# Moving work between the turns of a field-interaction tower: VectorE slots, gathers, and a prologue with early matmuls

### What is the reference?

```python
def _cin_layer(X0, Xi, W, b):          # X0 (512, 39, 16)
    H = W.shape[0]                     # 128
    Wr = W.reshape(H, F0_, Fi)
    return jnp.einsum('hjk,bjd,bkd->bhd', Wr, X0, Xi) + b[None, :, None]
...
for W, b in Ws:                        # layers 0, 1, 2
    Xi = _cin_layer(X0, Xi, W, b)
    res.append(Xi.sum(axis=2))         # only the sum over d leaves a layer
z = jnp.concatenate(res, axis=1)
...
h = jnp.maximum(h @ W_top1 + b_top1, 0.0)   # h = [z, dense_ctx]
h = jnp.maximum(h @ W_top2 + b_top2, 0.0)
y = h @ W_top3
```

### Which lines change?

Slot kinds go from one pattern for all tiles to a table by tile: each tile of the bodies has four D slots in place of three (the last body has that in every other tile). The skipped banks move from 8.5, 17.5, 26.5, 35.5 to 4.5, 14.5, 24.5, 34.5, and the eviction x1 stands 0.4 slots earlier. In the first body the gathers move from places 3 to 16.5 to places 13 to 34, and the pair products behind them. In the prologue the load `emb_t` is issued ahead of `xa` and `xb`, five matmuls whose result nobody reads run before the first layer, the transposes run before the first layer, and ScalarE copies their result before the eviction x1.

```diff
-KIND = "AVDVVDVVDV"
-NV = NS - KIND.count("D")
+KINDS = ["AVDVVDVDVD"] * TG
+KINDS_LAST = ["AVDVVDVDVD", "AVDVVDVVDV"] * 2
...
-MIDDLE = dict(m=[1.4 + 4.6 * c for c in range(NCH)], x1=(30, 31), o=[21, 30, 40, 50], e=24.5,
-              n=[8.5, 17.5, 26.5, 35.5], g=[3 + 1.5 * i for i in range(QF)], p=[20 + 2.2 * c for c in range(NCH)],
-              q=[], r=[12.5, 22.5, 32.5, 42.5])
-FIRST = dict(MIDDLE, m=[9 + 3.2 * c for c in range(NCH)], q=[0.1 * c for c in range(NCH)])
-LAST = dict(MIDDLE, o=[21, 30, 38, 50])
+MIDDLE = dict(m=[1.4 + 4.6 * c for c in range(NCH)], x1=(29.6, 30.6), o=[21, 30, 40, 50], e=24.5,
+              n=[4.5, 14.5, 24.5, 34.5], g=[3 + 1.5 * i for i in range(QF)], p=[20 + 2.2 * c for c in range(NCH)],
+              q=[], r=[12.5, 22.5, 32.5, 42.5], kinds=KINDS)
+FIRST = dict(MIDDLE, m=[9 + 3.2 * c for c in range(NCH)], q=[0.1 * c for c in range(NCH)],
+             g=[13, 15, 17, 19, 23, 25, 27, 29, 33, 34], p=[35 + 0.5 * c for c in range(NCH)])
+LAST = dict(MIDDLE, o=[21, 30, 38, 50], kinds=KINDS_LAST)
...
+                sp.dma_start(emb_t[0:NF, par, :],
+                             bass.AP(xt.tensor, g * GC + 19 * B * D, [[B * D, NF], [1, GC]])).then_inc(s_embt[par], 16)
                 sp.dma_start(xa[0:PP, par, :], rows_at(19, 0)).then_inc(s_ab[par][0], 16)
                 for c in range(NCH):
                     sp.dma_start(xb[0:PP, par, c, :], rows_at(XBASE[c], 1)).then_inc(s_ab[par][c], 16)
-                sp.dma_start(emb_t[0:NF, par, :],
-                             bass.AP(xt.tensor, g * GC + 19 * B * D, [[B * D, NF], [1, GC]])).then_inc(s_embt[par], 16)
...
             pe.wait_ge(s_const, 7 * 16)
             pe.wait_ge(s_w0sum, 1)
+
+            pe.wait_ge(s_w1hi, 6)
+            for i in range(5):
+                nc.tensor.matmul(y[i], ident[:, :], w1_raw[:, 0:512], start=True, stop=True)
+            transposes(0, 0, y[YB - 1])
             for c in range(NCH):
                 first_layer(0, 0, c)
-            transposes(0, 0, y[YB - 1])
...
+            fields_out(0, 0, y[YB - 1])
             x1_out(0, 0)
-            fields_out(0, 0, y[YB - 1])
```

More of the change, by code:

```diff
@@ L73, in chain_order @@
         for k in range(1, NS):
-            steps.append((t * NS + k + (LAG_V if KIND[k] == "V" else 0.2), (KIND[k], t, k)))
+            kind = at["kinds"][t][k]
+            steps.append((t * NS + k + (LAG_V if kind == "V" else 0.2), (kind, t, k)))
     return steps
@@ L85, in act_order @@
 def act_order(at):
-    steps = [(t * NS + k, (KIND[k], t, k)) for t in range(TG) for k in range(NS) if KIND[k] != "D"]
+    steps = [(t * NS + k, (at["kinds"][t][k], t, k)) for t in range(TG) for k in range(NS)
+             if at["kinds"][t][k] != "D"]
     steps += [(at["e"] + 0.5, ("E", 0, 0)), (at["x1"][0], ("X", 0, 0))]
@@ L162, in chained, with kind_of, scaled @@
     return n if isinstance(body, int) and body == 0 else count(body, CHAINS, n - LATE)
-SCALED_AT = {(t, k): t * NV + k + 1 - KIND[:k + 1].count("D") for t in range(TG) for k in range(NS)}
+SCALED = TG * NS - sum(kinds.count("D") for kinds in KINDS)
+def kind_of(g, t, k):
+    return (KINDS_LAST if body_of(g) == "last" else KINDS)[t][k]
+def scaled(g, t, k):
+    kinds = "".join(KINDS_LAST if body_of(g) == "last" else KINDS)[:t * NS + k + 1]
+    return count(g, SCALED, len(kinds) - kinds.count("D"))
 def count(g, per_group, within):
@@ L426, in free_after @@
                     t, k = divmod(a, NS)
-                    if KIND[k] == "A":
-                        pe.wait_ge(s_scaled, count(of, TG * NV, SCALED_AT[t, k]))
+                    if kind_of(of, t, k) == "A":
+                        pe.wait_ge(s_scaled, scaled(of, t, k))
                     else:
-                        pe.wait_ge(s_chain, chained(of, (KIND[k], t, k)))
+                        pe.wait_ge(s_chain, chained(of, (kind_of(of, t, k), t, k)))
                 elif kind == "E":
@@ L576, in fields_out @@
                     act.wait_ge(s_embd, count(g, 16 * TB, -16 * TB))
-                    act.wait_ge(s_scaled, count(g, TG * NV, -TG * NV))
+                    act.wait_ge(s_scaled, count(g, SCALED, -SCALED))
                     act.wait_ge(s_chain, chained(g - 2, tile_chain(g - 2, TG - 1)[-1]))
@@ L597, in scale @@
                 act.wait_ge(s_y, count(g, SG, t * NS + k + 1))
-                to = acc[:, t % 2, :] if KIND[k] == "A" else ps
-                if KIND[k] == "A":
+                to = acc[:, t % 2, :] if kind_of(g, t, k) == "A" else ps
+                if kind_of(g, t, k) == "A":
                     of, of_t = (g, t - 2) if t >= 2 else (g - 1, t + 2)
@@ L704, in add @@
                 prev = previous(g, ("V", t, k))
-                dve.wait_ge(s_scaled, count(g, TG * NV, SCALED_AT[t, k]))
+                dve.wait_ge(s_scaled, scaled(g, t, k))
                 if prev is not None:
```

### What does the profiler show before the change?

The page is one execution under the profiler, slowest core; times in us unless marked ns, Lnnn a source line. Parts: engine busy times, 40 slices in busy tenths (PEclk is TensorE's granted clock), DMA queues, the critical chain, the costliest instruction groups (busy, mean ns, idle before and its releaser), DMA issues.

```text
span 687.7 us, 11824 instructions
## 1 busy us (share of the span) xinstructions
PE 640.1 (93%) x2492; PEld 454.0 (66%) x2492; DVE 529.6 (77%) x1233; ACT 524.9 (76%) x1881; POOL 403.1 (59%) x490
## 2 busy tenths in 40 slices
PE   0396999999999999999999999999999999998998
PEld 0154677777777777777777777777777777765563
DVE  2654788888888978888888888888888788886641
ACT  0364888788888888898888888888888888996641
POOL 6787667585848484858576676858482621112320
PEclk9998999999999999999999999999999999999999
DMA  6555131314040403131221314130404000600000
GB/s 219 129 132 130 39 95 13 121 13 122 8 125 6 126 5 105 26 83 50 50 83 29 103 13 120 13 119 9 123 8 125 2 5 0 234 1 0 1 1 0
DMA packets 66835, 44.53 MB, mean 65 GB/s; under 512 B 47457, under 2 KB 50401, under 8 KB 66546
## 3 DMA queue, kind: packets, MB, share of 16 engines
q1 hardware_dynamic: 61682, 42.85, 21.3%
q0 software_dynamic: 5120, 1.32, 2.7%
HBM read 40.89 MB, written 1.94 MB: 62 GB/s over the span
## 4 chain that ended last, share of the span: by engine, by line
PE 60%; issue 18%; DVE 8%; POOL 8%; ACT 4%; DMA 1%; SPq 1%; DVEq 0%; POOLq 0%; ACTq 0%
PE y L469 13%; PE y L470 12%; PE y L471 12%; PE ps_x L456 12%; DVE acc L708 4%; DVE acc L699 4%; POOL xb L665 2%; PE y L477 2%; PE y L539 2%; POOL halves L784 2%; POOL rows L770 2%; ACT y L606 1%; ACT acc L606 1%; PE y L520 1%; POOL fold L788 1%
## 5 line engine op out<-in xcount | busy, mean ns | idle before, releaser
L606 ACT ACTIVATE y<-y,embs 128x128 f32<-128x128 f32 x1472 | 398.7, 387 | 60.5 <-PE y L471 58.4
L708 DVE TENSOR_TENSOR acc<-y,acc 128x512 f32<-128x512 f32 (+1 forms) x384 | 256.2, 669 | 78.7 <-ACT y L606 61.9
L469 PE MATMUL y<-w_hi,x_hi 128*128 128x512 f32 (+1 forms) x640 | 299.9, 469 | 7.9 <-DVE acc L699 6.5
L470 PE MATMUL y<-w_lo,x_hi 128*128 128x512 f32 (+1 forms) x640 | 247.8, 387 | 0.0
L471 PE MATMUL y<-w_hi,x_lo 128*128 128x512 f32 (+1 forms) x640 | 246.8, 386 | 0.0
L699 DVE SCALAR_TENSOR_TENSOR acc<-y,embs,acc 128x128 f32<-128x128 f32 x768 | 216.4, 344 | 14.2 <-PE y L471 2.6
L770 POOL DMA_INDIRECT rows<-in_table,idx x160 | 153.2, 958 | 55.9 <-issue 42.4
L469 PEld LDWEIGHTS y<-w_hi,x_hi 128*128 128x128 f32 x640 | 120.4, 188 | 70.3 <-issue 17.9
L470 PEld LDWEIGHTS y<-w_lo,x_hi 128*128 128x128 f32 x640 | 120.8, 189 | 41.8 <-issue 21.9
L784 POOL TENSOR_TENSOR halves<-acc 128x256 f32<-128x256 f32 x64 | 47.0, 734 | 169.5 <-DVE acc L708 169.1
L456 PE MATMUL ps_x<-xb,w0s 117*128 117x512 f32 x224 | 116.9, 608 | 28.9 <-DVE xb L665 28.9
(11 more groups left out here) (57 smaller groups left out, 207.5 us busy)
## 6 DMA issues: line engine op xcount, KB each, us to landing
xb<-xt SPq DMA_DIRECT2D x112, 234.0 KB
xa<-xt SPq DMA_DIRECT2D x16, 234.0 KB
rows<-in_table,idx POOLq DMA_INDIRECT x160, 2.4
outer<-in_w SPq DMA_DIRECT2D x1, 2496.0 KB, 11.7
xb<-in_w SPq DMA_DIRECT2D x1, 2496.0 KB, 9.6
embd<-embs SPq DMA_DIRECT2D x128, 10.0 KB, 1.8
xt<-rows SPq DMA_DIRECT2D x80, 20.0 KB, 1.6
emb_t<-xt SPq DMA_DIRECT2D x16, 78.0 KB
```

Of the source, the lines that this page charges most:

```text
L469: nc.tensor.matmul(o[:, 0:n], hi, w_hi[:, c], start=True, stop=False)
L470: nc.tensor.matmul(o[:, 0:n], hi, w_lo[:, c], start=False, stop=False)
L606: last = nc.scalar.mul(to[:, c], ps[:, c], embs[:, par, t, f:f + 1])
L708: nc.vector.tensor_tensor(a[:, 0:n], ps[:, 0:n], a[:, 0:n], ALU.add).then_inc(s_chain, 1)
```

### How fast was the old version?

| | before |
|---|---|
| median of 3 runs | 694.28 us (692.86 to 694.95) |
| the profiled execution's own time | 689.61 us |
| its span in the trace | 687.7 us |
| granted TensorE clock, mean | 0.993 |
| TensorE (PE) busy | 640.1 us, 93% |
| VectorE (DVE) busy | 529.6 us, 77% |
| ScalarE (ACT) busy | 524.9 us, 76% |
| GpSimd (POOL) busy | 403.1 us, 59% |

### What was predicted before the run?

TensorE was taken to bound the kernel in all three places of the change, so its waits count: 694.3 - 7.5 (first body) - 7 (middle bodies) - 1 (prologue) = 678.8 us; predicted 679 us, between 671 and 687.5.

### Faster or slower?

The edit saved 3.1% of the run time.

The changed kernel takes 672.5 us (670.77 to 672.56, 4 runs) beside 693.82 us (692.86 to 694.95, 4 runs): a ratio of 0.9686, 95% interval 0.9664 to 0.9708, that is 20 to 23 us less. The two profiled executions, 689.61 and 672.52 us, lie 17.1 us apart, since the one of before lies 4.2 us under the median of its kernel.

The account below looks back on a forecast made before the run.

Parts of the forecast that it names:

- The wait in the middle bodies: Middle bodies: a slot waits for a late D slot's bank; 0.5 us of bubbles per body go, 7 us over 14.
- ScalarE's relief as a third reason for that gain: Middle bodies: ScalarE has one scaling fewer per tile, listed beside the skipped bank and earlier x1; no size of its own.
- The price of the fourth D slot: Middle bodies: D slot 1.13 us, add 0.71 us on VectorE; about 0.3 us more per tile, 1.2 us per body.
- the strongest way to the other side: Bodies: VectorE with the fourth D slot becomes the limit, costing 13 us against 8.5 gained, about 698 us; slower 0.06.
- The first body: First body: putting the fold ahead of all gathers removes TensorE's 6.27 us pause and the slower running after it; gain 7.5 us.
- That the displaced gathers and pair products still end before the second body needs them: First into second body: the moved gathers and pair products should still finish in time; no size given.
- The prologue: Before the first body: matmuls ahead of the first layer's 14 records (8.54 us) let it start at speed; gain 1 us.
- the delay of the rows by 0.5 us: Prologue: rows still arrive one by one, and emb_t now delays them by 0.5 us.
- The last body about as it is: Last body: its time should stay about the same; no gain or loss counted.

### Why the prediction held, and where its steps missed

The forecast was 679 us, between 671 and 687.5; it came to 672.5. The direction and the places were right, the largest term came out at nearly twice what I gave it, and three smaller steps missed.

The main cause of the measured outcome is the wait at the head of each middle body. There TensorE's first slot waited for the PSUM bank of a D slot, one that VectorE scales and adds by itself, and VectorE ended it late. The moved skipped banks (places where the rotation of banks leaves one out) and the earlier eviction x1 (layer 0's result, taken out of PSUM by ScalarE and then VectorE) took most of 0.97 us from each of 13 bodies, 36.57 to 35.60 us, 12.55 us in all, 12.29 of them in the first tile of the body. Shown by runs: with the skipped banks alone moved, the kernel took 683.49 us beside 692.82 and the period was 35.90; with everything but them 35.87; with everything but the earlier x1 35.90; with everything but the fourth D slot 35.63; with all of it 35.60.

- *The wait in the middle bodies, 0.5 us in each of 14, 7 us.* Right in mechanism, mis-sized: 12.55 us, 0.97 in each of 13 (the second body gained nothing, see below). I had seen up to 1 us and counted half of it beside the cost of the fourth D slot; nearly all of it went. Measured from one body's mark to the next, the excess was plain before: the slot started 1.89 us after the last one of the body, 0.82 us once nothing holds it. The profile's PE busy time hid most of it: between 200 and 400 us it was 198.11 us before and 200.00 after, 0.95% more, where the count of its records rose from 801 to 823, 2.7%, and the period fell by 2.5%. The Trainium skill ("Perfetto Trace Analysis", section "Tensor Engine Instruction (MATMUL, LD_WEIGHTS)") says that TensorE's reported ends are computed from the size of the instruction and are "a model, not a measurement"; by that rule a short wait can vanish in the overlap of two records, and these traces agree, with the 0.95 and 2.7% above.
- *ScalarE's relief as a third reason for that gain.* Wrong: with the old slot kinds put back in the changed kernel the time was 672.75 us and the period 35.63 us. The fourth D slot was worth 0.85 us over 13 bodies and cost 0.61 us in the last one; 672.75 and 672.5 us show no difference in the time.
- *The price of the fourth D slot, 1.2 us of VectorE per body.* Right in size, though it does not follow from the two prices given for it: 1.13 us for a D slot less 0.71 for an add are 0.42 a tile, 1.7 a body. In effect the slot that changes hands is the tile's last and short one, a D slot of three blocks at 0.87 us for an add of 128x384 at 0.56, so 0.3 a tile. In all 30.75 us of busy time per body became 31.92 (168.40 of 200 us at a period of 36.52, 179.34 at 35.60). It lies off the path, since TensorE still sets the period (busy 200.00 of 200 us); so the strongest way to the other side, VectorE as the limit of the bodies, did not come about.
- *The first body, 7.5 us from the fold behind seven gathers and the clock that fell in the pause.* Right: 8.74 us in the changed kernel, 8.02 with the gathers' move alone, which took the kernel to 685.36 us beside 692.82. With the pause went the low clock: 0.53 from 62 to 68 us before, 1.00 from 57 to 66 us in the changed kernel. The other 0.7 us fit the moved banks (42.24 us in place of 42.95 with them alone).
- *That the displaced gathers and pair products still end before the second body needs them.* This step failed. The pair products stand before the first body's last fold on GpSimd, so that fold came late, and TensorE waited 0.88 us for it. The second body lost 1.1 us in one tile and so kept 36.7 us in place of 35.6.
- *The prologue, 1 us by itself.* Wrong as a term of its own: alone it measured 693.41 beside 692.82 us. What it does is real: the first layer's slow records, 1.06 us each beside 0.59, are gone behind the five early matmuls, and from the first write of gathered rows to the first slot, three traces with the old prologue show 20.5 to 21.6 us and five with the new one 19.4 to 20.3. But TensorE then waited at the first outer product for GpSimd, which does not start sooner. Only together with the moved gathers can it count, and there it lies inside the sum and was not measured alone. Of the delay of the rows by 0.5 us nothing is seen: the first layer starts at 30.5 to 31.6 us with the early load, and at 31.0 and 31.1 in two of the three traces without it.
- *The last body about as it is.* Near: 33.36 to 33.77 us, by the alternating slot kinds (33.16 without them). The stretch behind it was 3.49 us longer in the changed kernel's trace, by a longer time at the low clock; whether the change has a part in that is not shown: the three traces with alternating kinds in the last body have the longest such stretch, but with the old kinds put back the mean clock was 0.992 in three of four executions as well, as in three of four of the changed kernel, so the kinds need not be the cause.

The traces themselves account for 17.0 us and the medians for 21.3. The profiled execution of before was 4.2 us under its median. In that trace the gathered rows went out at 18.58 us, in the seven others at 19.89 to 20.21, and its tail was among the two shortest. The other executions have no trace, but their mean granted clock is on record and goes with their time: in one series of 13 of the kernel before, four at 0.993, as in the trace, took 690.5 to 691.8 us, four at 0.990 took 692.7 to 693.5, and four at 0.988 took 694.2 to 694.7 (the last one, at 0.995, took 690.6). A clock lower by 0.005 is 3.5 us in 690. So most of the 4.2 us is likely a shorter time at the low clock; this is argued from the sizes, and where the executions without a trace lost it is not shown. The two large terms, 8.74 and 12.55 us, make 21.3 by themselves; that this is also the difference of the medians is in part chance, as the clock of the tail goes into both.

### What carries over to other kernels?

Where buffers rotate, measure the period of the loop at a fixed instruction and split it by stage: a wait of less than a microsecond at one place per turn was worth 12.55 us here, and TensorE's busy share showed a third of it. Skipping a buffer in front of the one slot that is late, and moving the step that comes in between on the draining engine to an idle spot of the engine that feeds it, both attack the same wait: their gains don't add (8.2 us for the first alone, 8.1 for the second together with the fourth D slot, 12.55 with all). An engine with a fixed order of work needs its urgent short steps ahead of its long, patient ones, also in the first turn, and a start that is made earlier paid nothing here while the next wait did not move with it (693.41 us beside 692.82 with the new prologue alone).

### What did the runs show of the hardware?

The clock in the tail varied by more than I had expected, and the pause before it does not settle by how much. From the last slot of the last body to the end of the last matmul the eight traces show 58.1 us (two), 59.8 (three) and 61.4 to 61.5 (three). TensorE's pause before the last outer product was 1.67 us in the kernel before, and in the changed kernel without the skipped banks too; these two had 58.1 and 61.4 us. Windows of the latter kernel, the last numbers being the granted clock, DMA share and GB/s:

```profile
619.00:633.00 14.00, 13.55 (x21) 5.57 (x22) 6.65 (x8) 5.91 (x13) 3.78 (x5) 0.63 0.01 2
```

A mean of 0.63 over 14 us is 5.2 us lost at 1.2 GHz, beside 1.7 us before, after the same pause. The mean clock also differs between runs of one kernel: 0.988 to 0.993 in seven runs of the kernel before, 690.24 to 694.49 us. So a microsecond or two at such a place is not to be put down to a change by one trace. The Trainium skill ("TensorE: Matmul & The Clock Gate", section "Part 1: The HAM clock gate (the "warmup" mystery)") says that how many matmuls at the start of one and the same kernel run at the low clock varies from run to run; the three traces with the old prologue agree, as four, five and six records of their first layer take 1.06 us or more before the others take 0.59 to 0.75.

A gather holds GpSimd for some 1.25 us (a bar of 0.94 us and 0.30 us of issue in the kernel before), and there seven of them stood in a row ahead of the fold. The Trainium skill ("Perfetto Trace Analysis", section "DMA Instruction — SWDGE (GPSIMD)") says that such a bar ends when the descriptors are written and not when the data has moved; the traces agree, as the next gather starts 1.25 us after the last one, while in the kernel before the first write of a group's rows started at 18.58 us, 2.5 us after its last gather had begun at 16.05.
